# Attention stage of a six-stage block: rotary multiplies read PSUM on VectorE, root by logarithm and exponential on ScalarE, value results taken up in pairs, and preparation steps moved in the expert stages

## The chip, the cores and the metric

The kernel runs on one core of a Trainium2 chip. The metric is the device time of one execution in microseconds; the kernel before takes 1040.69 us (median of three runs, 1040.30 to 1042.31). The engines are named as in the profile: PE (TensorE, matrix products), PEld (its weight loads), DVE (VectorE), ACT (ScalarE), POOL (GpSimd) and SP (SyncE, which issues the DMAs here). They run side by side and wait for each other through semaphores.

## What is computed

`x` has 8 sequences of 256 tokens with 128 channels. Six residual stages change it in turn:

```python
x = x + 0.5 * _L0_ffn_ref(_layernorm(x, axis=-1), ...)   # F0: 16 experts, top 2, and 2 shared units
x = x + _L0_attn_ref(_layernorm(x, axis=-1), ...)        # AT
x = x + 0.5 * _L0_ffn_ref(_layernorm(x, axis=-1), ...)   # F0 again
x = x + 0.5 * _L1_ffn_ref(_layernorm(x, axis=-1), ...)   # F1
x = x + _L1_attn_ref(_layernorm(x, axis=-1), ...)        # LA
x = x + 0.5 * _L1_ffn_ref(_layernorm(x, axis=-1), ...)   # F1 again
```

The change lies in F0 and AT. Attention, cut to what matters (8 heads of 128 channels, causal):

```python
q, k = _rope(_rmsnorm(q)), _rope(_rmsnorm(k))     # rmsnorm: x / sqrt(mean(x*x) + 1e-6)
# rope: [even*cos - odd*sin, even*sin + odd*cos], halves of the 128 channels
s = einsum('bhid,bhjd->bhij', q * mult, k * mult) - 1e30 * mask
o = einsum('bhij,bhjd->bhid', softmax(s), v)
return einsum('bhid,hdm->bim', o, wo)
```

## The kernel before

Every engine has a program written out by hand, in stage order F0, AT, F0, F1, LA, F1 (`_STAGES`). Within one engine instructions run in the order written; what crosses engines is a semaphore. Nothing else sets the order.

**F0** works on four chunks (`c`) of 512 tokens. In each chunk 18 units (`i`: two shared, 16 experts) pass through: PE `up` (two products of three 16-bit matmuls each, for 32-bit accuracy), ACT `silu`, DVE `hidden`, ACT `high_part`, POOL `low_part`, PE `down`. Other work is hung on unit numbers: the layer norm of the next chunk and its transposition (`begin`/`finish` on DVE, `scale_and_shift` on POOL, `normalise0` on ACT, `rows0` on PE into PSUM bank 7, `high0` on ACT, `low0` on DVE), the router (`logits`, `top_two`, `gates`, `turn_gates`), the way back of the previous chunk's result (`copy_result`, `turn_result`, `add_result`) and, right after, the same layer norm for the next stage's chunk `c - 1`. Bank 7 serves all of these in turn. The next stage's last chunk is prepared after the stage's end.

**AT** first multiplies the value and output weights of each head into one (`vo`: L879, split into two 16-bit parts by L947 and L1020), and prepares the last chunk (`prep_*`). Then come 16 rounds: 8 sequences by 2 groups (`g`) of 4 heads. A round's work is spread over four passes of `emit`, so that at any time one round projects (`proj_`), one turns (`turn_`), one scores (`core`) and one closes (`last_`). `h` runs over 4 heads, or over 4 projections `u` (q and k for two blocks of 128 tokens). The first three and last four passes are written out; the twelve between stand in a hardware loop (`eng.Fori`, L855) with addresses and semaphore values from registers.

For each `u`: PE `project` (banks 0 and 1 in turn), ACT `squares` (L969) and `copy_out` to `qn` (L974, tile `lent`), DVE `sums` (L1031). For each pair of `u`, POOL `scale` adds the epsilon (L1089) and raises 128x8 numbers to the power -0.5 (L1092). ACT `scale_q` (L983) multiplies q by that in four 128-column pieces. Then DVE `cosines` (L1042) and POOL `sines` (L1106, two halves) read `qn`; DVE `rotated` (L1051) adds the two; PE `turn` (L910) transposes to bank 3 and ACT `turned` (L991) copies out. For each head: PE `scores` (L918, L919; banks 4, 5), ACT `exps` (L960, L962), POOL `mask` (L1117), PE `values` (L928 to L930; bank 6 for even heads, bank 7 for odd), DVE `add_values`: a reciprocal of two row sums (L1059) and two multiply-adds into `x` (L1064). `values` of a head waits until the head before the last has been taken from its bank:

```python
pe.wait_ge(s("pv_taken"), nth(i, HG, h))
o = bank(6 + h % 2)
```

The second F0 begins when AT is over: its chunk 0 is normalised by `begin(puse, 0)`, `normalise0`, `rows0`, `high0`, `low0`, and then come `logits` and the first unit.

Of the kernel before, what the change touches and what calls it, by code (L numbers as in the profile page):

```python
# [30 lines left out]
HG = 4  # L31
# [66 lines left out]
def mr_no(stage, c):  # L98

    return sum(p not in ((1, 3), (3, 3)) for p in PREPS[:PREPS.index((stage, c))])  # L100


def macaron_kernel(nc, a, out):

    ctx = ExitStack()
    with ctx:
# [88 lines left out]
        qn = lent[:, :].rearrange("p (g u c) -> p g u c", g=2, u=4)  # L195
# [5 lines left out]
        rl = sb("rl", [P, 2, TPB])  # L201
        off[0] = 0
# [244 lines left out]
        def rows0(pe, puse, c, after):  # L447
# [5 lines left out]
            for k in range(TPC):  # L453
                last = nc.tensor.transpose(bank(7)[:, k * P:(k + 1) * P], xn[:, c * TPC + k, :], ident[:, :])
            last.then_inc(s("tp_ready"), 1)

        def f0_tensor(pe, use, puse):
            def up(c, i):
# [10 lines left out]
                if n >= 2:  # L469
                    wait_up_read(pe, n - 2)  # L470
                matmul3(pe, bank(2 + r), guh[:, u, us], gul[:, u, us], xTh[:, cs], xTl[:, cs]).then_inc(s("f0_u"), 1)
# [16 lines left out]
            def logits(c, after):  # L488
                pe.wait_ge(s("xT_ready"), XT0 + after)
                for k in range(TPC):  # L490
                    ts = slice((c * TPC + k) * P, (c * TPC + k + 1) * P)
                    last = matmul3(pe, bank(7)[:, k * E0:(k + 1) * E0], xTh[:, ts], xTl[:, ts], rwh[:, :], rwl[:, :])
# [16 lines left out]
            rows0(pe, puse, 0, None)  # L509
            if use == 0:  # L510
                pe.wait_ge(s("rw_split"), 1)
            logits(0, prep_no(puse, 0) + 1)
            for c in range(NC):
                q = use * NC + c
                ahead, behind_ = c + 1 < NC, c > 0
                for i in range(U0):
# [5 lines left out]
                    if c == 0 and i == 1:  # L522
                        turn_gates(0)
                    if ahead and i == 4:
                        rows0(pe, puse, c + 1, ("gT_copied", q + 1))
                    if ahead and i == 7:
                        logits(c + 1, prep_no(puse, c + 1) + 1)
                    if ahead and i == 10:
                        turn_gates(c + 1)
                    if behind_ and i == (12 if ahead else 4):  # L530
                        turn_result(c - 1, ("gT_copied", q + 2 if ahead else q + 1))
# [4 lines left out]
            turn_result(NC - 1, ("xT_ready", XT0 + prep_no(puse + 1, NC - 2) + 1))  # L536

        def f0_scalar(act, use, puse):
# [20 lines left out]

            def normalise0(stage_, c):  # L560
                act.wait_ge(s("mr_ready"), mr_no(stage_, c) + 1)
                for t in slots(c):
# [1705 lines left out]
```

## Time and profile before

| | us |
|---|---|
| median of three runs | 1040.69 |
| the profiled execution | 1040.46 |
| its span from first to last instruction | 1038.70 |
| F0, first time, to its last addition to `x` | 0 to 178.05 |
| AT, to its last addition to `x` | 178.05 to 423.07 |
| F0, second time, to its last addition | 423.07 to 600.33 |
| F1, LA, F1 | 600.33 to 1038.70 |

All numbers come from one profiled execution. Times are microseconds from the start of its span. The stage limits are the ends of the last DVE additions to `x` (L662 in F0, L1064 in AT). A group line names line, engine, operation and tiles; `arena`, `work`, `lent` and `atw` are large tiles cut into many buffers, so the line tells which buffer is meant. Of PE's time the record is busy from issue to modelled end, and the next matmul is issued before that.

### The profile page before, as it was taken

How to read it: one execution, taken by the hardware profiler on the slowest of the kernel's cores; microseconds unless marked ns; L12 is line 12 of the kernel's file. 1: busy time of each engine (PE TensorE's matmuls, PEld its weight loads, DVE VectorE, ACT ScalarE, POOL GpSimd, SP SyncE). 2: the span in 40 equal slices, each digit the busy share in tenths (PEclk: the TensorE clock that was granted, in tenths of full speed). 3: DMA queues.
4: the chain of work that ended last, by engine and by line, in shares of the span. 5: the costliest groups of instructions: out<-in, count | busy, mean ns of one | idle time of the engine just before them, and what ended most of it. 6: DMA issues, size and time to landing. Idle time of an engine off the chain costs nothing.

```text
span 1038.7 us, 18333 instructions
## 1 busy us (share of the span) xinstructions
PE 863.5 (83%) x5452; PEld 512.1 (49%) x5452; DVE 718.2 (69%) x1578; ACT 640.2 (62%) x1367; POOL 586.5 (56%) x625
## 2 busy tenths in 40 slices
PE   4999998588888888689898826878999999993586
PEld 2444444266666666444444314654555555552364
DVE  4877866578888887477776655944777777785573
ACT  4776665689888997467666633435666655562252
POOL 4766575599999999247566622730323233242263
PEclk9999999799999999899999956998999999996699
DMA  4843322000000000054322100007666676760001
GB/s 143 273 152 105 132 103 82 0 2 1 0 0 0 0 0 1 23 184 143 113 103 95 68 0 2 1 2 193 164 155 171 153 168 169 167 168 1 1 1 42
DMA packets 34867, 85.14 MB, mean 82 GB/s; under 512 B 4262, under 2 KB 21286, under 8 KB 30630
## 3 DMA queue, kind: packets, MB, share of 16 engines
q1 hardware_dynamic: 34796, 84.27, 28.9%
q8 instruction: 35, 0.57, 0.2%
q14 instruction: 36, 0.29, 0.1%
HBM read 78.62 MB, written 5.64 MB: 81 GB/s over the span
## 4 chain that ended last, share of the span: by engine, by line
PE 46%; DVE 15%; issue 14%; POOL 13%; ACT 8%; DMA 1%; DVEq 1%; ACTq 0%; POOLq 0%; SPq 0%
PE psum L1656 15%; POOL arena L1106 5%; PE psum L298 4%; PE psum L299 4%; PE psum L300 4%; PE psum L1645 3%; DVE psum L645 3%; DVE work L650 2%; POOL rq L1092 2%; ACT xn L563 2%; POOL rt L762 2%; PE psum L1256 1%; PE psum L918 1%; POOL rstd L352 1%; PE psum L485 1%
## 5 line engine op out<-in xcount | busy, mean ns | idle before, releaser
L762 POOL TENSOR_TENSOR rt<-work,rt 128x512 f16<-128x512 f32 x144 | 166.9, 1161 | 117.5 <-ACT rt L551 117.3
L1793 ACT ACTIVATE arena<-psum,shiftj 128x512 f32<-128x512 f32 (+31 forms) x272 | 119.3, 494 | 90.5 <-PE psum L1645 89.9
L1656 PE MATMUL psum<-arena,guh 128*128 128x512 f32 (+31 forms) x544 | 169.4, 435 | 2.0 <-DVE arena L1877 1.5
L1656 PEld LDWEIGHTS psum<-arena,guh 128*128 128x128 f32 x544 | 91.9, 191 | 67.5 <-issue 46.7
L645 DVE TENSOR_TENSOR psum<-work,psum 128x512 f32<-128x512 f32 x128 | 88.7, 693 | 51.3 <-ACT work L544 29.0
L544 ACT ACTIVATE work<-psum 128x512 f32<-128x512 f32 x144 | 85.0, 591 | 58.2 <-PE psum L300 57.6
L1106 POOL TENSOR_TENSOR arena<-lent,arena 128x256 f32<-128x256 f32 x128 | 118.6, 946 | 1.7 <-ACT lent L983 1.4
L298 PE MATMUL psum<-xTh,gul 128*128 128x512 f16 (+1 forms) x300 | 116.9, 390 | 0.0
L551 ACT ACTIVATE rt<-work 128x512 f16<-128x512 f32 x144 | 90.0, 625 | 39.6 <-DVE work L650 36.3
L299 PE MATMUL psum<-xTl,guh 128*128 128x512 f16 x288 | 112.3, 390 | 0.0
L300 PE MATMUL psum<-xTh,guh 128*128 128x512 f16 x288 | 111.7, 388 | 0.0
L1991 POOL TENSOR_TENSOR lent<-lent,work 128x472 f32<-128x472 f32 (+6 forms) x42 | 45.4, 1082 | 89.9 <-DVE arena L1877 89.6
L1877 DVE TENSOR_SCALAR arena<-arena 128x1542 f32<-128x1542 f32 (+16 forms) x68 | 50.5, 742 | 39.2 <-ACT arena L1793 38.5
L1051 DVE TENSOR_TENSOR arena<-work,arena 128x512 f32<-128x512 f32 x64 | 48.5, 758 | 35.7 <-issue 32.4
L650 DVE TENSOR_TENSOR work<-psum,gbuf 128x512 f32<-128x512 f32 x86 | 59.5, 692 | 18.5 <-DMA gbuf<-gdr 4.6
L1092 POOL TENSOR_TENSOR rq<-rms,neghalf 128x8 f32 (+1 forms) x32 | 67.4, 2107 | 5.2 <-POOL rms L1089 3.5
L910 PE MATMUL psum<-ident,arena 128*128 128x128 f32 x256 | 42.9, 292 | 31.3 <-DVE arena L1051 31.2
L1489 POOL TENSOR_TENSOR arena<-work,arena 128x512 f16<-128x512 f32 x32 | 44.1, 1398 | 43.5 <-ACT work L1365 43.1
L1897 DVE TENSOR_TENSOR work<-psum,atw 128x512 f32<-128x512 f32 (+10 forms) x96 | 53.4, 564 | 13.7 <-DMA atw<-wdr 6.8
L1042 DVE TENSOR_TENSOR work<-lent,arena 128x512 f32<-128x512 f32 x64 | 60.8, 950 | 2.6 <-ACT lent L983 2.6
L485 PE MATMUL psum<-rt,wd 128*128 128x512 f16 x144 | 54.6, 379 | 3.6 <-POOL rt L762 3.6
L482 PE MATMUL psum<-rt,wd 128*128 128x512 f16 x144 | 54.6, 379 | 0.0
(252 smaller groups left out, 2108.2 us busy)
## 6 DMA issues: line engine op xcount, KB each, us to landing
atw<-wdr SPq DMA_DIRECT2D x32, 1024.0 KB, 9.0
gbuf<-gdr SPq DMA_DIRECT2D x43, 512.0 KB, 3.7
work<-gdr SPq DMA_DIRECT2D x21, 512.0 KB, 3.8
wdr<-work SPq DMA_DIRECT2D x32, 128.0 KB
arena<-in_L_ffn_gate_up_w SPq DMA_DIRECT2D x4, 512.0 KB, 6.1
x<-in_L_attn_x SPq DMA_DIRECT2D x4, 256.0 KB, 6.1
arena<-in_L_ffn_down_w SPq DMA_DIRECT2D x4, 256.0 KB, 6.7
atw<-in_L_ffn_w SPq DMA_DIRECT2D x1, 1024.0 KB, 5.4
```

What stands on the lines that cost most here:

```text
L298: nc.tensor.matmul(o, ll, rh, start=True, stop=False)
L299: nc.tensor.matmul(o, lh, rl_, start=False, stop=False)
L300: return nc.tensor.matmul(o, lh, rh, start=False, stop=True)
L544: nc.scalar.activation(sg[:, n % 2, :], bank(n % 2), ACT.Silu, scale=1.0 / WSCALE).then_inc(s("f0_sg"), 1)
L551: nc.scalar.activation(hh[:, n % LAG, :], hT[:, n % 2, :], ACT.Copy).then_inc(s("f0_hh"), 1)
L645: nc.vector.tensor_tensor(bank(4), sg[:, r, :], bank(2 + r), ALU.mult).then_inc(s("f0_su"), 1)
L650: nc.vector.tensor_tensor(hT[:, r, :], bank(4), gring[p % RING0][:, (i - SH) % 2, :], ALU.mult).then_inc(s("f0_hT"), 1)
L762: nc.gpsimd.tensor_tensor(hl[:, n % LAG, :], hT[:, n % 2, :], hh[:, n % LAG, :], ALU.subtract).then_inc(s("f0_hl"), 1)
L1092: nc.gpsimd.tensor_tensor(rq[:, ds(j, 1), 2 * t * HG:(2 * t + 2) * HG], rms[:, 2 * t:2 * t + 2, :].rearrange("p u h -> p (u h)"), neghalf[ ...
L1106: last = nc.gpsimd.tensor_tensor(rpB[:, u % 2, :].rearrange("p (h d) -> p h d", h=HG)[:, :, k * half:(k + 1) * half], qn[:, g, u, :].rearr ...
L1656: last = nc.tensor.matmul(pair(bank(4 + n % GR), lo, hi, len(PAIRS[i])), dxs[:, g // BPC % 2, int(right), g % BPC, jt, :], u, start=(m == ...
L1793: last = nc.scalar.activation(u, pair(bank(n % PR), lo, hi, len(PAIRS[i])), ACT.Relu, bias=shiftj[:, col:col + 1], scale=-1.0 if right els ...
```

## The change

In AT:

- The rotation reads the projections from PSUM: DVE does the cosine product (now L1059) and both sine halves (L1063) from bank 0 or 1, and POOL adds the two (`rotated`, L1120). ACT's copy to `qn` is gone. The factor of q is multiplied in after the rotation by POOL, one instruction per block of 128 tokens with the factor broadcast (`scale_q`, L1127).
- The power -0.5 is taken by ACT as `exp(-0.5 * ln(ss + eps))` on 128x8 numbers (`norms`), with a table set that has both functions.
- `add_values` runs for two heads at a time: one reciprocal of four row sums over banks 6 and 7, then four multiply-adds, and `pv_taken` counts per bank.
- The hardware loop is written out (`at_steps`), with constants for semaphores and addresses.
- The last chunk of AT is prepared in its pass 0, the second F0's chunk 0 in passes 16 and 17 (bank 3), and `vo` is folded in two halves through bank 7 in the first F0's last chunk.

In F0: `rows0`, `logits`, `turn_gates`, `turn_result` and their partners stand two or three units later; the next stage's chunk `c - 2` is transposed at unit 2 of chunk `c`, where its chunk `c - 1` was transposed at unit 17; in the last chunk chunk 1 and chunk 2 follow each other, at units 2 and 11.

```diff
@@ F0, PE @@
-                    if ahead and i == 4:
+                    if c >= 2 and i == 2:
+                        rows0(pe, puse + 1, c - 2, ("f0_added", q - 1))
+                    if ahead and i == 6:
                         rows0(pe, puse, c + 1, ("gT_copied", q + 1))
...
-                    if behind_ and i == (17 if ahead else 9):
+                    if not ahead and i == 11:
                         rows0(pe, puse + 1, c - 1, ("f0_added", q))
+                    if use == 0 and not ahead and i == 13:
+                        fold_tensor(pe, 0, ("xT_ready", XT0 + prep_no(puse + 1, c - 1) + 1))
+                    if use == 0 and not ahead and i == 16:
+                        fold_tensor(pe, 1, ("vo_split", 1))
...
+            if use == 0:
+                turn_result(NC - 1, ("vo_split", 2))
@@ AT, ACT @@
-                def copy_out(u):
-                    b, g, j = proj_
-                    act.wait_ge(s("rot_ready"), nth(j, QKU, u))
-                    nc.scalar.activation(qn[:, g, u, :], bank(u % 2), ACT.Copy).then_inc(s("qn_ready"), 1)
...
+            def norms(j, t):
+                n = j * TPB + t
+                act.wait_ge(s("ss_ready"), j * QKU + 2 * t + 2)
...
+                nc.scalar.activation(rms[:, 2 * t:2 * t + 2, :], ss[:, 2 * t:2 * t + 2, :], ACT.Ln,
+                                     bias=rmseps[:, 0:1]).then_inc(s("rms_ready"), 1)
+                act.wait_ge(s("rms_ready"), n + 1)
+                nc.scalar.activation(rq[:, j, 2 * t * HG:(2 * t + 2) * HG], rms[:, 2 * t:2 * t + 2, :].rearrange("p u h -> p (u h)"),
+                                     ACT.Exp, scale=-0.5).then_inc(s("rq_ready"), 1)
@@ AT, DVE @@
+            def rotation(j, u):
+                n = j * QKU + u
+                dve.wait_ge(s("sq_ready"), n + 1)
+                if n >= 2:
+                    dve.wait_ge(s("rot_ready"), n - 1)
+                o = bank(u % 2).rearrange("p (h d) -> p h d", h=HG)
...
+                nc.vector.tensor_tensor(a, o, cs, ALU.mult)
+                half = HD // 2
+                for k in range(2):
+                    to, of = slice(k * half, (k + 1) * half), slice((1 - k) * half, (2 - k) * half)
+                    last = nc.vector.tensor_tensor(b[:, :, to], o[:, :, of], sn[:, :, to], ALU.mult)
+                last.then_inc(s("rp_ready"), 1)
...
+            def add_values(due):
+                i, h1 = due
+                if h1 % 2 == 0:
+                    return
+                m = (i * HG + h1) // 2
+                dve.wait_ge(s("pv_ready"), 2 * m + 2)
+                nc.vector.reciprocal(rl[:, :, :], psum[:, 6:8, :].rearrange("p r (t c) -> p r t c", t=TPB)[:, :, :, C]).then_inc(
+                    s("rl_ready"), 1)
+                dve.wait_ge(s("rl_ready"), m + 1)
+                for r in range(2):
+                    if m or r:
+                        dve.wait_ge(s("pv_taken"), 2 * m + r)
...
@@ AT, POOL @@
+            def rotated(j, u):
+                n = j * QKU + u
+                pool.wait_ge(s("rp_ready"), n + 1)
+                if j:
+                    pool.wait_ge(s("tr_ready"), n - QKU + 1)
+                nc.gpsimd.tensor_tensor(qr[:, u, :], rpA[:, u % 2, :], rpB[:, u % 2, :], ALU.add).then_inc(s("rot_ready"), 1)
+            def scale_q(j, t):
+                pool.wait_ge(s("rq_ready"), j * TPB + t + 1)
+                pool.wait_ge(s("rot_ready"), j * QKU + 2 * t + 1)
+                v = qr[:, 2 * t, :].rearrange("p (h d) -> p h d", h=HG)
+                r = rq[:, j, 2 * t * HG:(2 * t + 1) * HG].unsqueeze(2).broadcast_to([P, HG, HD])
+                nc.gpsimd.tensor_tensor(v, v, r, ALU.mult).then_inc(s("qs_ready"), 1)
```

A quarter of a round, one projection and one head, stands so on DVE before, in the loop (`qn` lies in `lent`, the rotated rows in `arena`):

```order
L1042 TENSOR_TENSOR work<-lent,arena 128x512
L1030 REGISTER_ALU
L1031 TENSOR_REDUCE ss<-work 128x4
L1058 REGISTER_ALU
L1059 RECIPROCAL rl<-psum 128x2
L1061 REGISTER_ALU
L1064 SCALAR_TENSOR_TENSOR x<-psum,rl,x 128x128 x2
L1048 REGISTER_ALU
L1051 TENSOR_TENSOR arena<-work,arena 128x512
```

and half a round now, two projections and then two heads:

```order
L1059 TENSOR_TENSOR work<-psum,arena 128x512
L1063 TENSOR_TENSOR arena<-psum,arena 128x4x64 x2
L1070 TENSOR_REDUCE ss<-work 128x4
L1059 TENSOR_TENSOR work<-psum,arena 128x512
L1063 TENSOR_TENSOR arena<-psum,arena 128x4x64 x2
L1070 TENSOR_REDUCE ss<-work 128x4
L1080 RECIPROCAL rl<-psum 128x4
L1088 SCALAR_TENSOR_TENSOR x<-psum,rl,x 128x128 x4
```

Per projection DVE has gained the two sine halves and lost the addition, all its multiplies read PSUM, and the multiply-adds of two heads follow each other.

On POOL half a round of the loop reads so before:

```order
L1089 TENSOR_SCALAR rms<-ss 128x8
L1092 TENSOR_TENSOR rq<-rms,neghalf 128x8
L1106 TENSOR_TENSOR arena<-lent,arena 128x4x64 x2
L1117 AFFINE_SELECT arena<-arena 128x2x128
L1106 TENSOR_TENSOR arena<-lent,arena 128x4x64 x2
L1117 AFFINE_SELECT arena<-arena 128x2x128
```

and so now:

```order
L1120 TENSOR_TENSOR arena<-work,arena 128x512
L1127 TENSOR_TENSOR arena<-arena,rq 128x512
L1133 AFFINE_SELECT arena<-arena 128x2x128
L1120 TENSOR_TENSOR arena<-work,arena 128x512
L1133 AFFINE_SELECT arena<-arena 128x2x128
```

The power and the addition of epsilon have left POOL, the sine halves too; it adds and scales 512 columns at a time.

At the end of AT, DVE had before (the last head, then the layer norm of the second F0's chunk 0):

```order
L1064 SCALAR_TENSOR_TENSOR x<-psum,rl,x 128x128 x2
L708 BN_STATS stats<-x 128x6 x4
L327 BN_AGGR mv<-stats 128x2 x4
L656 TENSOR_TENSOR xTl<-psum,xTh 128x512
L673 COPY logit<-psum 128x64
```

and has now:

```order
L477 BN_STATS stats<-x 128x6 x4
L327 BN_AGGR mv<-stats 128x2 x4
L1080 RECIPROCAL rl<-psum 128x4
L1088 SCALAR_TENSOR_TENSOR x<-psum,rl,x 128x128 x4
L1080 RECIPROCAL rl<-psum 128x4
L1088 SCALAR_TENSOR_TENSOR x<-psum,rl,x 128x128 x4
L1080 RECIPROCAL rl<-psum 128x4
L1088 SCALAR_TENSOR_TENSOR x<-psum,rl,x 128x128 x4
L1080 RECIPROCAL rl<-psum 128x4
L1088 SCALAR_TENSOR_TENSOR x<-psum,rl,x 128x128 x4
L471 TENSOR_TENSOR xTl<-psum,xTh 128x512
L713 COPY logit<-psum 128x64
```

The statistics have moved ahead of the last eight heads; only the last step of the preparation still follows the last head.

## Rows read from the trace of the kernel before

**Rows 1.** Busy time, eight rounds: us, then PE, PEld, DVE, ACT, POOL (instructions), clock.

```profile
231.00:341.72 110.72, 95.68 (x593) 71.59 (x592) 91.55 (x193) 99.21 (x241) 107.68 (x129) 1.00 0.00 0
```

**Rows 2.** The chain that ended last, 285 to 315 us: start, length, what.

```profile
286.14 2.18 POOL rq L1092
...
313.82 2.18 POOL rq L1092
```

**Rows 3.** Groups of instructions, 231 to 342 us: count, busy us, mean ns, idle before.

```profile
L1106 POOL TENSOR_TENSOR arena<-lent,arena 128x256 f32<-128x256 f32 x64 | 59.3, 946 | 0.0
L1092 POOL TENSOR_TENSOR rq<-rms,neghalf 128x8 f32 x17 | 36.4, 2141 | 3.2 <-POOL rms L1089 2.5 <-ACT lent L974 0.7
...
L983 ACT ACTIVATE lent<-lent,rq 128x128 f32<-128x128 f32 x64 | 20.5, 390 | 4.6 <-POOL rq L1092 4.6
```

**Rows 4.** Timeline, 285 to 301 us: start, length, instruction, idle before.

```profile
285.30 0.15 DVE L1059 RECIPROCAL rl<-psum 128x2 f32<-128x2 f32 x1
...
285.57 0.61 DVE L1064 SCALAR_TENSOR_TENSOR x<-psum,rl,x 128x128 f32 x2
...
286.10 0.68 DVE L1051 TENSOR_TENSOR arena<-work,arena 128x512 f32<-128x512 f32 x1
...
286.70 0.69 DVE L1042 TENSOR_TENSOR work<-lent,arena 128x512 f32<-128x512 f32 x1
...
286.91 0.65 PE L910 MATMUL psum<-ident,arena 128*128 128x128 f32 x4 [0.52 <-DVE arena L1051]
...
287.40 0.38 PE L298 MATMUL psum<-atw,xTl 128*128 128x512 f16 x1
...
287.60 0.60 ACT L991 ACTIVATE arena<-psum 128x512 f32<-128x512 f32 x1 [0.30 <-PE psum L910]
...
288.70 0.59 PE L918 MATMUL psum<-arena 128*128 128x256 f32 x2
...
289.35 0.39 PE L928 MATMUL psum<-arena 128*128 128x129 f32 x2
...
289.80 0.39 PE L930 MATMUL psum<-arena 128*128 128x129 f32 x2
```

**Rows 5.** Single lines: duration ns min/median/max, first and last start, forms.

```profile
L650 DVE TENSOR_TENSOR work<-psum,gbuf x86: 690/692/693, 25.5 to 593.6; 128x512 f32<-128x512 f32 x86
L1042 DVE TENSOR_TENSOR work<-lent,arena x64: 677/950/1222, 193.8 to 410.6; 128x512 f32<-128x512 f32 x64
L701 DVE SCALAR_TENSOR_TENSOR wd<-arena,wd x9: 415/561/1194, 10.9 to 49.9; 128x256 f16<-128x256 f32 x9
L1991 POOL TENSOR_TENSOR lent<-arena,work x6: 1266/1272/1277, 720.7 to 892.8; 128x512 f32<-128x512 f32 x6
```

**Rows 6.** Timeline, 165 to 200 us: the end of F0 and the start of AT.

```profile
177.16 1.95 PE L879 MATMUL psum<-atw 128*128 128x128 f32 x16
177.36 0.69 DVE L662 SCALAR_TENSOR_TENSOR x<-psum,x 128x512 f32<-128x512 f32 x1 [3.72 <-PE psum L506]
...
186.09 0.59 PE L298 MATMUL psum<-atw,xTl 128*128 128x512 f16 x1 [2.75 <-DVE atw L1020]
...
187.61 0.60 ACT L969 ACTIVATE work<-psum 128x512 f32<-128x512 f32 x1 [2.33 <-issue]
...
188.31 0.69 DVE L1031 TENSOR_REDUCE ss<-work 128x4 f32<-128x512 f32 x1 [2.45 <-ACT work L969]
```

**Rows 7.** Timeline, 405 to 441 us: the end of AT and the second F0's start.

```profile
422.46 0.61 DVE L1064 SCALAR_TENSOR_TENSOR x<-psum,rl,x 128x128 f32<-128x128 f32 x2
...
430.28 0.69 DVE L656 TENSOR_TENSOR xTl<-psum,xTh 128x512 f16<-128x512 f32 x1 [5.66 <-ACT xTh L569]
...
431.37 0.59 PE L298 MATMUL psum<-xTh,gul 128*128 128x512 f16 x1
```

**Rows 8.** PE's waits, 60 to 178 us, then 440 to 600 us: total, times, longest.

```profile
PE psum L454 <- ACT xn L563: 4.6, 3, 1.7
...
PE psum L454 <- ACT xn L563: 10.9, 5, 4.0
```

More of the change, by code:

```diff
@@ L98, in mr_no @@
 def mr_no(stage, c):
-    return sum(p not in ((1, 3), (3, 3)) for p in PREPS[:PREPS.index((stage, c))])
+    return sum(p != (3, 3) for p in PREPS[:PREPS.index((stage, c))])
 def macaron_kernel(nc, a, out):
@@ L445, in wait_up_read, with rows0 @@
                 eng.wait_ge(s("f0_su"), gated_before(n) + 1)
-        def rows0(pe, puse, c, after):
+        def rows0(pe, puse, c, after, b=7):
             i = prep_no(puse, c)
@@ L470, in up @@
                     wait_up_read(pe, n - 2)
+                if use and c == 0 and i == 1:
+                    pe.wait_ge(s("logit0_out"), use * NC + 1)
                 matmul3(pe, bank(2 + r), guh[:, u, us], gul[:, u, us], xTh[:, cs], xTl[:, cs]).then_inc(s("f0_u"), 1)
@@ L718, in f0_vector @@
                 low_weights(0)
-            low0(puse, 0)
-            top_two(0)
+            low0(dve, puse, 0, 7 if use == 0 else 3)
+            top_two(0, 7 if use == 0 else 3)
             if use == 0:
@@ new lines, in at_steps, with fold_tensor @@
+        def at_steps(emit):
+            for k in range(AT_ROUNDS + 3):
+                emit(k, *(r if 0 <= r < AT_ROUNDS else None for r in (k - 3, k - 2, k - 1, k)))
+        def behind(last, core, h):
+            rnd, hh_ = (last, h + 2) if h < 2 else (core, h - 2)
+            return None if rnd is None else (rnd, hh_)
+        def fold_tensor(pe, half_, after):
+            if half_ == 0:
+                pe.wait_ge(s("ld_vo"), 32)
+            pe.wait_ge(s(after[0]), after[1])
+            for h in range(HG):
+                hs = slice((half_ * HG + h) * HD, (half_ * HG + h + 1) * HD)
+                last = nc.tensor.matmul(bank(7)[:, h * C:(h + 1) * C], rawvo[:, 0, hs], rawvo[:, 1, hs], start=True, stop=True)
+            last.then_inc(s("vo_psum"), 1)
@@ new lines, in fold_scalar, with fold_vector @@
+        def fold_scalar(act, half_):
+            act.wait_ge(s("vo_psum"), half_ + 1)
+            nc.scalar.activation(voh[:, half_ * CHUNK:(half_ + 1) * CHUNK], bank(7), ACT.Copy, scale=WSCALE).then_inc(s("hi_vo"), 1)
+        def fold_vector(dve, half_):
+            dve.wait_ge(s("hi_vo"), half_ + 1)
+            hs = slice(half_ * CHUNK, (half_ + 1) * CHUNK)
+            nc.vector.scalar_tensor_tensor(vol[:, hs], bank(7), WSCALE, voh[:, hs], ALU.mult,
+                                           ALU.subtract).then_inc(s("vo_split"), 1)
@@ L1066, in add_values, with emit @@
                     last.then_inc(s("pv_taken"), 1)
+            begin0(dve, puse, NC - 1)
+            finish0(dve, puse, NC - 1)
+            def emit(k, last_, core, turn_, proj_):
                 for h in range(HG):
-                    if rotation(turn_, proj_, h):
-                        cosines(*rotation(turn_, proj_, h))
-                    if proj_:
-                        sums(h)
+                    if proj_ is not None:
+                        rotation(proj_, h)
+                        sums(proj_, h)
@@ L1072, in emit @@
                     if behind(last_, core, h):
                         add_values(behind(last_, core, h))
-                    if rotation(turn_, proj_, h):
-                        rotated(*rotation(turn_, proj_, h))
-            at_loop(dve, emit)
-            dve.wait_ge(s("pv_taken"), 2 + AT_ROUNDS * HG)
+                    if k == 0 and h == 3:
+                        low0(dve, puse, NC - 1, 3)
+                    if k == AT_ROUNDS and h == 2:
+                        begin0(dve, puse + 1, 0)
+                        finish0(dve, puse + 1, 0)
```

534 lines of the change are left out of this document (238 added, 296 removed).

## The prediction

> **What bounds the kernel now.** I read the busy time by stretch first. Eight rounds of attention take 110.72 us, so a round takes 13.84; in each POOL is busy for 107.68/8 = 13.46, ACT for 12.40, PE for 11.96 and DVE for 11.44 [rows 1]. The chain of waits gives the same period from one power to the one two rounds later, (313.82 - 286.14)/2 = 13.84, and the power itself is on that chain [rows 2]. So attention runs at POOL's pace, with 13.84 - 13.46 = 0.4 us over its work. The groups say with what: 64 sine halves take 59.3 us and 17 powers 36.4 [rows 3]. The sine halves average 946 ns, while 128x512 additions of the same type on POOL elsewhere take 1272 [rows 5], or 636 for half the columns: something lengthens them. DVE's cosine products, which read two buffers of SBUF at the same time, spread from 677 to 1222 ns, and DVE's multiplies with one input in PSUM stay within 690 to 693 [rows 5]. I take it that the two engines hold each other up where DVE reads SBUF twice.
>
> At both ends of attention a chain of small steps stands alone. From the first F0's last addition (ends at 178.05) to the first projection (186.09) 8.0 us pass [rows 6]; from the last addition of a head (423.07) to the second F0's first unit (431.37) 8.3 [rows 7].
>
> **A round of the changed kernel, engine by engine.** POOL loses sine halves and powers and keeps (107.68 - 59.3 - 36.4)/8 = 1.5 us [rows 1, 3]. It gains six 512-column instructions per round, four additions and two scalings, at 1.27 [rows 5]: 1.5 + 7.6 = 9.1. No DVE instruction of the round reads SBUF twice any more, so I use the undisturbed 1.27.
>
> ACT loses the four-piece scalings, 20.5/8 = 2.6, and four copies; it gains four instructions of 128x8, for which I have no row. An upper bound is the 0.39 of a 128-column one [rows 3]. Without counting the copies it is 12.40 - 2.6 + 1.6 = 11.4 at most, with no long work added.
>
> DVE. Instructions follow each other after 0.60 us where they last 0.68 (286.10 to 286.70 [rows 4]), so 0.08 of a duration overlaps. A cosine product from PSUM costs 0.69 - 0.08 = 0.61, a sine half 0.415 - 0.08 = 0.34 (a 256-column instruction of two inputs, undisturbed [rows 5]), a sum over squares 0.60. Per projection 0.61 + 0.68 + 0.60 = 1.89. For two heads: 0.27 from the reciprocal to the first multiply-add (285.30 to 285.57), 0.61 for each two multiply-adds [rows 4], and some 0.15 because the second two wait for the first: 1.64. A round: 4 x 1.89 + 2 x 1.64 = 10.8.
>
> PE does what it did: a projection or a value projection 0.65 (two stand between 287.40 and 288.70), scores 0.65 (288.70 to 289.35), value products 0.67 (first to third 0.45, and one more step), a turn 0.49 (286.91 to 287.40) [rows 4]. A round: 4 x (0.65 + 0.65 + 0.67 + 0.49) + 2 x 0.65 = 11.1.
>
> **The chain that closes on itself.** Value products of an even head now wait until DVE has taken the head of that bank, which comes with its neighbour. On PE that wait has the turn and the next projection queued behind it, and DVE waits for that projection's squares. Step by step: DVE to PE 0.13 (286.78 to 286.91), value products 0.67, turn 0.49, projection two steps of 0.22 and 0.38 to its end = 0.81, to ACT 0.04 (287.56 to 287.60), squares 0.60 [rows 4], ACT to DVE 0.10 (188.21 to 188.31 [rows 6]), rotation 1.29, sum 0.60, reciprocal 0.27, multiply-adds of the first bank 0.61. Together 5.6 for two heads, 11.2 a round.
>
> So three limits lie within 4%: chain 11.2, PE 11.1, DVE 10.8. The round cannot be shorter than 11.2, and it will be longer, since each hold-up on one engine is passed on. POOL alone kept 0.4 over its work; I add as much: 11.6. The upper end is twice that for each of two colliding limits, 11.2 + 1.2 = 12.4. Sixteen rounds: 16 x (13.84 - 11.6) = **35.8 us less** (42 to 23).
>
> What speaks against it is that DVE now reads PSUM twelve times more a round. In the rows, a 512-column multiply from PSUM lasts 0.691 and the shortest from SBUF 0.677 [rows 5], 14 ns apart. The Trainium skill (VectorE: DVE Perf Modes, section "The TRN2 errata — SBUF-src ops pay a fixed extra latency per instruction") gives VectorE 58 cycles over the columns from SBUF and 120 from PSUM at 0.96 GHz, 65 ns more. By that rule, as an estimate from that page, the chain's three PSUM multiplies per two heads would cost 0.2 more, 0.4 a round and 6 us in all. The trace doesn't agree with it, and the sum goes by the trace.
>
> **The ends.** At the start the last chunk's layer norm and the fold leave the path, and the first projection follows the last transposition of F0. The table load stays on ACT ahead of the first squares; I take 7.5 of the 8.0. At the end the last step from `low0` (430.28) to the first unit (431.37) stays, 1.1 [rows 7]; statistics, scaling and transposition come earlier, beside the last heads. 8.3 - 1.1 = 7.2. Together **14.7 less** (8 to 15).
>
> **F0 pays some of it.** The fold comes to the first F0: 1.95 us of PE [rows 6], plus two hand-overs of bank 7, in which PE waits. For a like hand-over, the transposition that waits for ACT's normalising, PE idled 4.6 us in 3 times [rows 8]: 1.5 each. 1.95 + 3.0 = 5.0. In the second F0 two preparations of the next stage now fall into the last chunk, 9 units apart, behind the result's way back in the same bank. The mean wait there is 10.9/5 = 2.2, the longest 4.0 [rows 8]. Steps moved two units later give others more time, so this may be nothing. I take 2.2 (0 to 4). Together **7.2 more** (2 to 9). The hardware loop written out takes register instructions from the engines' queues; no row prices it, and the 0.4 above holds it.
>
> **Sum.** -35.8 - 14.7 + 7.2 = -43.3. On the profiled execution's own 1040.46 that is 997.2; the median of three is 1040.69, 0.02% away, so 997.
>
> **Rivals.**
> - *Reading PSUM holds DVE up.* The rows allow 692 - 677 = 15 ns for each of twelve multiplies [rows 5], 0.2 a round and 3 us in all; were it enough to make the round 12.0, it would be 16 x 0.4 = 6 more, 1003. Against it stand 86 multiplies that never left 690 to 693 ns. 6%. This is where the rule of the Trainium skill named above would lead, and by that page alone it would be 1003 as well.
> - *POOL remains longest.* No row shows a POOL multiply with a factor broadcast along the columns. At twice 1.27, POOL has 9.1 + 2.5 = 11.6, and with 0.4 the round is 12.0; as q's turn waits for it, up to 12.3: 16 x 0.7 = 11 more, 1008. 10%.
> - *The limits add up.* Half of PE's work in scores or its wait for `turned` falls into each chain: 12.4 to 13.2 a round, 1010 to 1023. For it: PE idles only some 0.5 us a round. Against: scores stand in front of the value products on PE and can run while DVE works. 11%.
> - *Slower: POOL lengthens DVE's multiplies.* If DVE's PSUM multiplies with a factor in SBUF were held up by POOL as the cosines are, by up to 1.222 - 0.677 = 0.55, and the halves like L701 by up to 0.78 each, a projection would cost 2.1 more, DVE's round 10.8 + 8.4 = 19.2, and the kernel 997 + 16 x 8.0 = 1125. It decides for slower from 14.3 a round, 0.87 more per projection, since 16 x 2.7 eats the 43. At the medians of these rows (0.27 + 2 x 0.15 = 0.57) it would be 13.5 a round and 1027. Against it: L650 runs beside POOL all through F0 and never varies. 5%, of which 1% ends level.
> - *The change doesn't shorten the round below the chain, and F0 pays nothing:* 11.2 a round and 2 us in F0, 985 to 989. 8%.
>
> **Chances and range.** The forecast, 989 to 1003, has 60%. The bounds of the round (11.2 to 12.4) are -6 and +13, of F0 -5 and +2, of the ends up to +7, which don't fall together: 985 to 1014 holds the forecast, the first two rivals, the last and a third of the third. A measurement of this kernel tells 0.2% (2 us) from no change. Faster 0.95, same 0.01, slower 0.04.
>
> **What would show it.** Right: eight rounds in 90 to 95 us; POOL busy for about 9 of each round, DVE for about 11; the cosine multiply at 690 ns with no spread; DVE waiting twice a round for ACT's squares; under 2 us from the last head to the second F0's first unit; the first F0 ending some 5 us later than 178. Wrong: PSUM multiplies well over 692 ns; POOL's scaling over 2 us; a wait of DVE for POOL's additions; a round above 12.4; an F0 stage more than 10 us longer.

## Result and profile after

The changed kernel takes 985.25 us (median of four runs, 984.38 to 985.88), the kernel before 1041.50 on the same chip: a ratio of 0.9459, 95% interval 0.9442 to 0.9476. The profiled execution took 984.38, its span is 982.6. The forecast was 997 with a range of 985 to 1014. So direction and range hold, but the gain is 56 us where 43.3 were summed up, and the time lies at the range's lower end.

The balance, from the same marks in both traces (ends of the last additions to `x`; rounds from eight of them):

| stretch | before | after | difference | forecast |
|---|---|---|---|---|
| F0, first time, to its last addition | 178.05 | 179.09 | +1.0 | +5.0 |
| AT, sixteen rounds | 16 x 13.84 | 16 x 11.256 | -41.3 | -35.8 |
| AT, what remains (start, first and last passes) | 23.6 | 16.0 | -7.6 | -7.5 |
| last head to the second F0's first unit | 8.3 | 1.2 | -7.1 | -7.2 |
| F0, second time, first unit to last addition | 168.96 | 168.78 | -0.2 | +2.2 |
| F1, LA, F1 | 438.4 | 437.5 | -0.9 | 0 |
| sum | | | -56.1 | -43.3 |

Busy time by engine in eight rounds, as in [rows 1] (columns: window, its length, then busy us and number of instructions of PE, PEld, DVE, ACT and POOL, granted clock, DMA share, GB/s):

```profile
244.13:334.18 90.05, 89.70 (x594) 70.40 (x592) 81.69 (x210) 71.83 (x176) 69.24 (x81) 1.00 0.01 1
```

A round takes 90.05/8 = 11.256 us. PE is busy for 11.21 of it, DVE for 10.21, ACT for 8.98, POOL for 8.65. POOL, which set the pace before, now stands idle for a quarter of the round, and PE for almost nothing. The chain of waits says the same; where [rows 2] goes through POOL's power, this one never leaves PE (250 to 262 us; shares by line, then start, us, what):

```profile
by line: PE psum L945 16.6%; PE psum L935 14.6%; PE psum L299 14.4%; PE psum L300 12.6%; PE psum L298 12.6%; PE psum L957 7.6%; PE psum L958 7.5%; PE psum L959 7.4%; PE psum L946 7.4%; issue 0.4%
...
251.07 0.43 PE psum L945 x2
...
252.40 0.44 PE psum L935 x4
252.83 0.21 PE psum L298
253.05 0.22 PE psum L299
253.26 0.22 PE psum L300
253.48 0.04 issue
253.52 0.70 PE psum L945 x2
```

The groups of instructions in the same eight rounds answer to [rows 3] and [rows 5] (count | busy, mean ns | idle before and what ended it):

```profile
L1120 POOL TENSOR_TENSOR arena<-work,arena 128x512 f32<-128x512 f32 x32 | 40.7, 1273 | 0.6
L1063 DVE TENSOR_TENSOR arena<-psum,arena 128x256 f32<-128x256 f32 x66 | 24.6, 414 | 0.0
L1059 DVE TENSOR_TENSOR work<-psum,arena 128x512 f32<-128x512 f32 x32 | 21.9, 686 | 7.2 <-ACT work L999 7.2
L1127 POOL TENSOR_TENSOR arena<-arena,rq 128x512 f32<-128x512 f32 x16 | 16.7, 1043 | 0.0
L1133 POOL TENSOR_SCALAR_AFFINE_SELECT arena<-arena 128x256 f32<-128x256 f32 x33 | 13.5, 408 | 21.3 <-ACT arena L991 11.9 <-PE psum L935 8.5
```

The cosine product from PSUM (L1059) lasts 686 ns on average and stays between 679 and 692, where the one from SBUF before spread up to 1222. POOL's addition keeps its undisturbed 1273. Before the 32 cosine products DVE waits 7.2 us in all for ACT's squares: it has time to spare, as the waits from 215 to 350 us (twelve rounds; us in total, times, longest) say too, twice a round. The second line is a wait of PE's weight load, once a round:

```profile
DVE work L1059 <- ACT work L999: 10.9, 24, 0.5
PEld psum L945 <- ACT arena L1016: 6.4, 12, 0.5
```

So not all of PE's busy time is work. The usual spacings of its matmuls (0.216 us for 512 or 256 columns, 0.11 for 128) add up to 10.93 us a round. Once a round the scores of the first head (L945) wait for ACT's copy of the last turned projection (L1016), with a single projection between the turn and them: in the chain above, 0.70 in place of 0.43 and the 0.04 of "issue" before it, 0.31 us together. The 0.02 that is left falls on the value products.

The end of the first F0 and the start of attention, which before were 8.0 us apart [rows 6]:

```profile
177.21 1.28 ACT L981 ACT_TABLE_LOAD   x1
...
178.15 0.63 PE L298 MATMUL psum<-atw,xTl 128*128 128x512 f16 x1
...
178.40 0.69 DVE L702 SCALAR_TENSOR_TENSOR x<-psum,x 128x512 f32<-128x512 f32 x1 [3.69 <-PE psum L542]
```

The first projection starts at 178.15, 0.94 us ahead of the end of F0's last addition (178.40 + 0.69). The table load lies beside the transposition of F0's result and delays nothing. And the other end, which took 8.3 us before [rows 7]:

```profile
373.93 1.25 DVE L1088 SCALAR_TENSOR_TENSOR x<-psum,rl,x 128x128 f32<-128x128 f32 x4
375.33 0.69 DVE L471 TENSOR_TENSOR xTl<-psum,xTh 128x512 f16<-128x512 f32 x1
...
376.39 0.38 PE L298 MATMUL psum<-xTh,gul 128*128 128x512 f16 x1
```

From the last multiply-add (ends at 375.18) to the first unit 1.2 us are left.

Two questions remain: why the round came out without the 0.4 us that I added for limits close together, and why F0 paid almost nothing.

### The profile page after: what moved, and what is told of

Read it like the earlier page. It is cut to its first block, busy times and chain, and to the rows that moved or that the text cites. A ratio compares the mean times of both kernels' runs of the same rounds, so it can differ in the third digit from the quotient of the medians.

```text
span 982.6 us, 17044 instructions
## 1 busy us (share of the span) xinstructions
PE 849.9 (86%) x5452; PEld 507.4 (52%) x5452; DVE 692.8 (71%) x1606; ACT 584.1 (59%) x1244; POOL 509.4 (52%) x533
## 4 chain that ended last, share of the span: by engine, by line
PE 59%; DVE 15%; issue 9%; ACT 7%; POOL 7%; DMA 1%; DVEq 1%; POOLq 0%; SPq 0%; ACTq 0%
PE psum L1677 16%; PE psum L298 6%; PE psum L300 5%; PE psum L299 5%; PE psum L1666 4%; PE psum L945 3%; DVE psum L690 3%; DVE work L695 3%; PE psum L935 2%; POOL rt L797 2%; PE psum L1277 1%; PE psum L946 1%; POOL rstd L352 1%; PE psum L521 1%; PE psum L957 1%
## 5 line engine op out<-in xcount | busy, mean ns | idle before, releaser
L594 ACT ACTIVATE work<-psum 128x512 f32<-128x512 f32 x144 | 84.6, 588 | 32.7 <-PE psum L300 32.5
L1120 POOL TENSOR_TENSOR arena<-work,arena 128x512 f32<-128x512 f32 x64 | 81.5, 1273 | 5.9 <-DVE arena L1063 4.1
L1510 POOL TENSOR_TENSOR arena<-work,arena 128x512 f16<-128x512 f32 x32 | 44.0, 1397 | 42.7 <-ACT work L1386 42.3
L521 PE MATMUL psum<-rt,wd 128*128 128x512 f16 x144 | 55.5, 385 | 10.4 <-POOL rt L797 10.2
L518 PE MATMUL psum<-rt,wd 128*128 128x512 f16 x144 | 55.2, 383 | 0.9 <-ACT rt L601 0.9
L519 PE MATMUL psum<-rt,wd 128*128 128x512 f16 x144 | 55.3, 384 | 0.0
L1059 DVE TENSOR_TENSOR work<-psum,arena 128x512 f32<-128x512 f32 x64 | 43.9, 686 | 15.9 <-ACT work L999 15.9
L298 PEld LDWEIGHTS psum<-xTh,gul 128*128 128x128 f16 (+1 forms) x300 | 29.7, 99 | 38.8 <-DVE psum L690 7.5
L1133 POOL TENSOR_SCALAR_AFFINE_SELECT arena<-arena 128x256 f32<-128x256 f32 x64 | 26.2, 409 | 42.3 <-ACT arena L991 27.4
```

The source lines that it names most:

```text
L298: nc.tensor.matmul(o, ll, rh, start=True, stop=False)
L521: nc.tensor.matmul(o, wd16[:, 0, u, :], hl[:, h, :], start=False, stop=(i == U0 - 1), skip_group_check=True).then_inc(s("f0_down"), 1)
L594: nc.scalar.activation(sg[:, n % 2, :], bank(n % 2), ACT.Silu, scale=1.0 / WSCALE).then_inc(s("f0_sg"), 1)
L1120: nc.gpsimd.tensor_tensor(qr[:, u, :], rpA[:, u % 2, :], rpB[:, u % 2, :], ALU.add).then_inc(s("rot_ready"), 1)
```

## Experiments: what sets the round

Theory 1: PE's own work sets the round, and nothing is added to it. Theory 2: the closed chain of the prediction (pair of heads, turn, projection, squares, rotation, sum, pair). Theory 3: limits that lie close together hold each other up.

**r1, less PE work beside the chain.** The value projections do one product in place of three (the low parts are left out).

```diff
-                matmul3(pe, bank(2), xTh[:, tok], xTl[:, tok], voh[:, cols], vol[:, cols]).then_inc(s("v_ready"), 1)
+                nc.tensor.matmul(bank(2), xTh[:, tok], voh[:, cols], start=True, stop=True).then_inc(s("v_ready"), 1)
```

> The changed kernel with one product in place of three in each value projection (the two products with low parts are left out): 4 x 0.216 = 0.86 us less of PE a round, none of it on the closed chain of the prediction. Theory 1 (PE's own work sets the round): 11.26 - 0.86 = 10.4 a round, 16 x 0.86 = 13.8 less, 971. Theory 2 (the closed chain of 11.2 sets it): the round stays at 11.2, 984 to 985.

One run: 979.10, and a round of 10.97. Neither theory is right alone. Taking 0.86 us from PE shortens the round by 0.29: PE's sequence, its one wait included, is the bound of the changed kernel, and 0.29 below it stands another limit. The chain of waits of this kernel shows which (start, us, what):

```profile
276.08 0.44 PE psum L935 x4
276.52 0.22 PE psum L298
276.73 0.22 PE psum L299
276.95 0.23 PE psum L300
277.18 0.02 issue
277.20 0.61 ACT work L999
277.81 0.02 issue
277.83 0.69 DVE work L1059
278.52 0.66 DVE arena L1063 x2
279.19 0.59 DVE ss L1070
279.78 0.10 DVE rl L1080
279.88 0.02 issue
279.90 0.62 DVE x L1088 x2
280.52 0.14 issue
280.66 0.46 PE psum L957 x2
281.12 0.22 PE psum L958 x2
281.34 0.22 PE psum L959 x2
281.56 0.44 PE psum L935 x4
```

This is the closed chain, step by step: turn, projection, squares, cosine, sine halves, sum, reciprocal, the first bank's multiply-adds, value products, and the next turn. It takes 281.56 - 276.08 = 5.48 us for two heads, 10.97 for a round, where the prediction had 5.6 and 11.2.

**r2 and r3, more DVE work on the chain and beside it.** The sum over the squares is done twice, for odd projections (r2, shown) or for even ones (r3, `u % 2 == 0`); the extra result goes to a place that nobody reads.

```diff
+                if u % 2:
...
+                    nc.vector.tensor_reduce(spare[:, :], sq[:, u % 2, :].rearrange("p (h d) -> p h d", h=HG), AX,
+                                            ALU.add).then_inc(s("spare"), 1)
                 nc.vector.tensor_reduce(ss[:, u, :], sq[:, u % 2, :].rearrange("p (h d) -> p h d", h=HG), AX,
                                         ALU.add).then_inc(s("ss_ready"), 1)
```

> The changed kernel with the sum over the squares done twice for the odd projections of a round, whose rotation lies on the closed chain of the prediction: 2 x 0.60 = 1.2 us more of VectorE a round, 11.4 in all. Theory 1 (no closed chain, VectorE's work against PE's): 11.4 to 11.5 a round, 988 to 989, the same as with the even ones. Theory 2 (closed chain): 2 x (5.6 + 0.6) = 12.4 a round, 1003. Theory 3 of the prediction's margin (close limits add 0.4): 11.8, 994.

> The same with the even projections of a round, which are not on the closed chain. Theory 1: 11.4 to 11.5 a round, 988 to 989. Theory 2: the chain stays 11.2 and VectorE's work of 11.4 sets the round, 11.4, 988. Theory 3 (close limits add 0.4): 11.8, 994.

Measured, one run each: 1000.32 with the odd ones and 987.57 with the even ones. Eight rounds of r2, then of r3, with the columns as above:

```profile
250.25:347.49 97.24, 93.31 (x595) 71.87 (x594) 91.20 (x225) 73.61 (x176) 69.11 (x81) 1.00 0.00 1
```

```profile
244.66:335.48 90.82, 90.50 (x594) 71.31 (x592) 89.69 (x225) 71.84 (x176) 69.16 (x81) 1.00 0.01 1
```

The same instructions, placed on the chain, make the round 97.24/8 = 12.155: 10.97 + 2 x 0.60 = 12.17. Beside the chain they make it 90.82/8 = 11.35, with DVE busy for 98.8% of it. So the chain is there and has the length that r1 showed, DVE at almost full load costs 0.1 us, and theory 3 falls (it wanted 11.8). PE's wait for ACT's copy keeps its 0.31 us a round in r1, r2 and r3, whatever DVE has to do.

**p1, more POOL work.** POOL's addition is done twice for odd projections, the first time to a place that nobody reads.

```diff
+                if u % 2:
...
+                    nc.gpsimd.tensor_tensor(spare[:, :], rpA[:, 1, :], rpB[:, 1, :], ALU.add).then_inc(s("spare"), 1)
                 nc.gpsimd.tensor_tensor(qr[:, u, :], rpA[:, u % 2, :], rpB[:, u % 2, :], ALU.add).then_inc(s("rot_ready"), 1)
```

> The changed kernel with GpSimd's addition done twice for the odd projections of a round: 2 x 1.27 us more of GpSimd, 8.65 + 2.54 = 11.19 a round, as much as PE has. Theory 1 (limits that lie close together don't add up): 11.26 to 11.35 a round, 985 to 987. Theory 3 of the prediction's margin (each costs 0.4): 11.7, 992. If GpSimd holds VectorE up where VectorE reads PSUM: cosine products above 0.69 us.

One run: 985.04. Eight rounds:

```profile
244.99:335.01 90.02, 89.70 (x594) 70.47 (x592) 81.67 (x209) 71.70 (x176) 87.69 (x98) 1.00 0.00 1
```

POOL goes from 69.24 to 87.69 us in eight rounds, 97% of the time, and the round stays at 11.253. DVE's busy time does not move (81.69 to 81.67): beside these instructions of DVE, POOL holds nobody up.

**c1, the rotation's input in SBUF.** The three products of the rotation read normalised rows in SBUF; all else is the changed kernel.

```diff
-                o = bank(u % 2).rearrange("p (h d) -> p h d", h=HG)
+                o = xn[:, TPC:2 * TPC, :]
```

> The changed kernel with the three products of the rotation reading normalised rows in SBUF in place of the projection in PSUM, so that VectorE reads SBUF twice, as before the change (the rotated values are no longer those of the projection). Theory of the prediction (VectorE and GpSimd hold each other up where VectorE reads SBUF twice): cosine products spread from 0.68 to 1.2 us, GpSimd's additions rise above 1.27; at the medians of the rows before 0.57 us more for each projection, 2.3 a round, 12.5 a round, 1005. Rival (the spread before had another cause): 0.68 us with no spread, additions at 1.27, 11.26 a round, 985.

One run: 1030.81. A round takes 14.15 us, more than before the change (13.84). The groups in eight rounds of this kernel:

```profile
L1063 DVE TENSOR_TENSOR arena<-xn,arena 128x256 f32<-128x256 f32 x64 | 44.1, 727 | 0.0
L1120 POOL TENSOR_TENSOR arena<-work,arena 128x512 f32<-128x512 f32 x32 | 40.6, 1268 | 16.9 <-DVE arena L1063 16.9
L1059 DVE TENSOR_TENSOR work<-xn,arena 128x512 f32<-128x512 f32 x33 | 31.1, 943 | 1.4
L1133 POOL TENSOR_SCALAR_AFFINE_SELECT arena<-arena 128x256 f32<-128x256 f32 x33 | 24.4, 738 | 10.4 <-ACT arena L991 10.4
L1127 POOL TENSOR_TENSOR arena<-arena,rq 128x512 f32<-128x512 f32 x16 | 23.8, 1489 | 0.0
```

Against the changed kernel the cosine product grows from 686 to 943 ns, a sine half from 414 to 727, POOL's scaling from 1043 to 1489 and its mask from 408 to 738. POOL's addition keeps 1268. DVE pays 0.26 + 2 x 0.31 = 0.88 us for each projection, 3.5 a round, and so becomes the bound itself (eight rounds, DVE busy for 98%):

```profile
260.68:373.89 113.21, 93.33 (x594) 71.92 (x594) 110.67 (x210) 74.90 (x176) 86.55 (x81) 1.00 0.00 1
```

The timeline shows who waits for whom (start, us, engine, line):

```profile
304.55 0.67 DVE L1070 TENSOR_REDUCE ss<-work 128x4 f32<-128x512 f32 x1
304.71 1.27 POOL L1120 TENSOR_TENSOR arena<-work,arena 128x512 f32<-128x512 f32 x1 [0.69 <-DVE arena L1063]
305.31 1.22 DVE L1059 TENSOR_TENSOR work<-xn,arena 128x512 f32<-128x512 f32 x1
305.93 1.49 POOL L1127 TENSOR_TENSOR arena<-arena,rq 128x512 f32<-128x512 f32 x1
306.45 1.80 DVE L1063 TENSOR_TENSOR arena<-xn,arena 128x256 f32<-128x256 f32 x2
```

The cosine product starts at 305.31, while POOL's addition runs until 305.98, and ends 0.54 us late; POOL's scaling begins at 305.93 under the cosine product and ends 0.45 late. The addition keeps its length: it waits for the rotation (L1063) and so begins while DVE sums (L1070), with one input from SBUF. The Trainium skill ("SBUF — State Buffer", section "Who interferes with whom") states this as a rule: a VectorE instruction with two inputs in SBUF contends with a GpSimd instruction that reads SBUF, and whichever begins first goes through while the other waits. The rows agree: 0.54 is about what was left of the addition (0.67).

The expectation had taken 0.57 us for each projection from the medians of before, and longer additions; 0.88 came, and the additions did not grow. Here three products of DVE meet POOL, where before it was one.

So without reading PSUM the rest of the change gives no shorter round, but a longer one than before.

**a1, the pair undone.** Each head has its own reciprocal and gives its bank back.

```diff
-                if h1 % 2 == 0:
-                    return
-                m = (i * HG + h1) // 2
-                dve.wait_ge(s("pv_ready"), 2 * m + 2)
-                nc.vector.reciprocal(rl[:, :, :], psum[:, 6:8, :]...)
+                n, r = i * HG + h1, h1 % 2
+                dve.wait_ge(s("pv_ready"), n + 1)
+                nc.vector.reciprocal(rl[:, r, :], bank(6 + r)...)
...
-                for r in range(2):
```

> The changed kernel with the results taken up head by head: a reciprocal for each head and the bank released after its own head. Theory 1 (PE's own work sets the round, VectorE has 1.0 us of each round to spare): VectorE's work grows by 2 x 0.27 to 10.75 a round, the round stays at 11.26 to 11.3, 985 to 986. Theory 2 of the prediction (the pair closes a chain of 11.2): the chain opens, but PE's 11.2 stays: 984 to 986. Rival (VectorE is the bound in truth and the reciprocal counts): 11.8 a round, 994.

Measured: 984.04, ratio 0.9439 (0.9416 to 0.9461), the changed kernel within its interval. The round is 11.233. In eight rounds (243.60 to 333.46 us) DVE is busy for 83.50 us, against 81.69 in the changed kernel: 1.8/8 = 0.23 more a round, and nobody waits for it. The pair saves DVE work where DVE isn't the bound: it gains nothing here.

**u1, the loop alone.** The kernel before with its hardware loop written out.

```diff
-            with eng.Fori(0, BATCH - 2) as b:
+            for b in range(BATCH - 2):
```

> The kernel before with its loop over the sequences of attention written out and nothing else. If the registers and branches of the loop cost nothing beside GpSimd's work: 1041, no change. If the 0.4 us by which a round exceeds GpSimd's work is the loop's: 12 rounds x 0.4 = 5 less, 1036.

Measured: 1043.12, ratio 1.0007 (0.9991 to 1.0023), no change. Its rounds take 13.745 us, 0.09 less than before; in the kernel before the middle sine halves of a round follow those of the last one after 13.92 and 13.75 us by turns, 0.17 for each turn of the loop over two rounds. That is 1 us over the twelve rounds in the loop, less than these runs can tell. The loop is not where the 2.58 us a round went.

## Experiments: what F0 paid

Lengths of the chunks in us, from the first `silu` of a chunk to the first of the next, the last one to the `silu` of its last unit:

| | first F0, chunks 0 to 3 | second F0, chunks 0 to 3 |
|---|---|---|
| before | 43.75, 38.49, 39.12, 35.32 | 41.24, 41.47, 40.73, 35.32 |
| after | 40.66, 36.58, 38.97, 40.59 | 39.43, 36.89, 40.58, 41.48 |
| f1, fold in attention | 41.93, 36.58, 38.96, 37.60 | 39.43, 36.89, 40.59, 41.55 |
| f2, later preparation | 42.17, 36.58, 38.95, 36.04 | 39.56, 36.88, 40.58, 38.53 |
| f3, earlier units | 42.22, 36.54, 38.81, 40.57 | 42.14, 37.63, 40.57, 40.42 |
| b1, both and earlier shift | 42.26, 36.58, 37.01, 34.33 | 39.25, 36.87, 38.38, 35.90 |

The last chunk did become longer, by 5.3 and 6.2 us; the earlier ones paid it back. (Chunk 0 of the first F0 lies between 40.7 and 42.3 in kernels that do the same there.)

In the last chunk of the changed kernel's second F0 the waits are (us in total, times, longest):

```profile
ACT xn L460 <- POOL nmr L489: 7.2, 2, 3.9
DVE psum L690 <- ACT work L594: 6.4, 3, 4.5
DVE work L686 <- ACT work L594: 5.6, 1, 5.6
```

ACT stands in front of its normalising until POOL has scale and shift, 7.2 us in two times, with the units' `silu` (L594) queued behind it, and DVE waits for that. So there is a second candidate beside the fold.

**f1, the fold in attention.** It goes to the first pass of attention, on banks 4 and 5, which nobody uses there yet; `fold_scalar` and `fold_vector` move with it.

```diff
-                    if use == 0 and not ahead and i == 13:
-                        fold_tensor(pe, 0, ("xT_ready", XT0 + prep_no(puse + 1, c - 1) + 1))
-                    if use == 0 and not ahead and i == 16:
-                        fold_tensor(pe, 1, ("vo_split", 1))
...
                         project(proj_, h)
+                    if k == 0 and h < 2:
+                        fold_tensor(pe, h)
```

> The changed kernel with the fold (value and output weights) moved from the last chunk of the first F0 to the first round of attention, where PE has idle time, on banks 4 and 5. Theory of the prediction (the fold costs F0 5.0 us, through two hand-overs of bank 7): 3 to 5 us less than the changed kernel, 980 to 982. Rival (the last chunk is long because ScalarE waits for GpSimd's scale and shift, 3.3 us there and 3.9 us in the second F0, which has no fold): at most the fold's own 1.95 us of PE, 983 to 985, and the last chunk of the first F0 stays near 39 us.

Measured: 982.22, ratio 0.9416 (0.9393 to 0.9438). The first F0's last chunk goes from 40.59 to 37.60, and attention's rounds stay as they were. The fold costs 3.0 us in F0, 3.0 less in all: more than its PE work (1.95), less than the 5.0 of the prediction. Of the two hand-overs of bank 7 that the prediction had at 1.5 each, the trace of the changed kernel shows one: the fold (L888) waits once, 1.4 us, for the last step of the preparation before it (L471).

**f2, the preparation at other units.** In the last chunk POOL's scale and shift comes one unit earlier, the steps after it one unit later.

```diff
-                    if behind_ and i == (17 if ahead else 9):
+                    if behind_ and i == (17 if ahead else 8):
                         scale_and_shift(pool, puse + 1, c - 1)
...
-                    if not ahead and i == 9:
+                    if not ahead and i == 10:
                         normalise0(act, puse + 1, c - 1)
```

> The changed kernel; in the last chunk of both F0 GpSimd's scale and shift comes one unit earlier, and normalising, its transposition, the copies and the fold one unit later. Theory of the prediction (hand-overs of bank 7 cost, not the normalising): no change, 984 to 986. Rival (ScalarE's wait for scale and shift, 3.3 and 3.9 us, holds the units up): 3 to 3.5 us less in each F0, 978 to 979.

Measured: 975.19, ratio 0.9357 (0.9333 to 0.9382). The last chunks lose 4.6 and 3.0 us. In the second F0's last chunk ACT's wait for scale and shift falls from 7.2 us in two times to 3.9 in one, 3.3 for the 3.0 that the chunk gains: this wait held the units up. The edit moves both ends of the wait, and in the first F0 the fold too; b1 below moves scale and shift alone in other chunks. (The profiled run of this kernel was 7.7 us above its median, so only the chunks are read from it. They give 7.5 of the 10.1 us between the medians; where the rest lies is open.)

**f3, the units of before in chunks 0 and 1**, for this step and the nine that belong to it (normalising, the copies, router and gates).

```diff
-                    if ahead and i == 6:
+                    if ahead and i == (4 if c < 2 else 6):
                         rows0(pe, puse, c + 1, ("gT_copied", q + 1))
...
```

> The changed kernel with the steps of the next chunk's preparation in chunks 0 and 1 of both F0 back at the units of the kernel before (two units earlier). If the later units are what chunks 0 and 1 won (3.1 and 1.9 us in the first F0, 1.8 and 4.6 in the second): 11 us more, 996. If chunk 1 won because the next stage's preparation left it: only chunk 0's 4.9 us come back, 990. If neither depends on the units: 985.

Measured: 989.13, ratio 0.9490 (0.9464 to 0.9516), 3.9 more than the changed kernel, though the intervals of the two ratios overlap; the chunks say more. The second F0 loses 2.7 us in chunk 0 and 0.7 in chunk 1. But chunk 1 stays far below before (36.54 for 38.49, 37.63 for 41.47): its gain hardly hangs on the units. Two things remain different there: the next stage's preparation (normalising and transposition), which left chunk 1 for later ones, and the way back of the previous chunk's result, which stands two units later. I take it for the first; no run parts the two. In the first F0 the units make no difference that these runs can tell.

**b1, a version that beats both.** The edits of f1 and f2, and POOL's scale and shift one unit earlier in chunks 1 and 2 too.

```diff
-                    if behind_ and i == (17 if ahead else 9):
+                    if behind_ and i == (16 if ahead else 8):
                         scale_and_shift(pool, puse + 1, c - 1)
```

> Both earlier edits together (the fold in the first round of attention, the later preparation in the last chunk of F0), and GpSimd's scale and shift of the next stage one unit earlier in chunks 1 and 2 too (16 for 17), in front of which ScalarE waited 2.8 and 3.9 us at the beginning of chunks 2 and 3. If such waits hold the units up: the fold's 3.0, 4.6 and 3.0 of the later preparation less some 1.2 that both count, and 1 to 2 us for each of four chunks: 985.25 - 9.4 - 6 = 970, last chunks near 35 and 37 us. Rival (PE has other work in those 3 to 4 us, and the unit in front of which it is due matters little): 975 to 976, chunk 2 stays at 39.0 and 40.6 us.

Measured: 968.60 (966.71 to 969.65), ratio 0.9296 (0.9282 to 0.9310), 16.7 us less than the changed kernel. Chunks 2 become 2.0 and 2.2 us shorter, the last chunks 6.3 and 5.6. Busy times in the last chunks of the first F0, for the changed kernel, then for this one:

```profile
130.94:171.54 40.60, 37.14 (x182) 17.75 (x181) 25.81 (x45) 24.91 (x49) 24.93 (x27) 1.00 0.22 79
```

```profile
130.91:165.24 34.33, 34.33 (x166) 16.39 (x165) 24.99 (x44) 24.76 (x47) 23.95 (x25) 1.00 0.26 93
```

PE idles 3.5 us in the first and not at all in the second, which has the same units to do, without the fold. No wait of ACT for POOL's scale and shift is left among the largest there.

## Why the prediction was right, and where it was off

**POOL as the bound of before, and reading PSUM as the way out: right.** That the two engines hold each other up where DVE reads SBUF twice was inferred from spreads in [rows 3, 5]; c1 shows it by taking the one step back. The rival in which POOL lengthens DVE's multiplies from PSUM as well would have needed what c1 shows only for two SBUF inputs; with PSUM the cosine products stay at 679 to 692 ns, and at 678 to 692 with POOL busy for 97% (p1).

**The terms of a round.** POOL 9.1 forecast, 8.65 measured (the scaling with a broadcast factor takes 1.04 us, not 1.27; the rival of twice 1.27 falls). ACT at most 11.4, measured 8.98: I had left four copies of 0.58 in, and the 128x8 instructions take 0.29 and 0.21, not 0.39. DVE 10.8, measured 10.2. PE 11.1, measured 11.21; that the two agree is in part luck, as the turn was taken at 0.49 where its matmuls follow each other in 0.44, 0.2 too much a round, and the wait of 0.31 for ACT's copy was not in the sum. Closed chain 11.2, measured 10.97 (r1, r2).

**The 0.4 us on top: wrong, 16 x 0.35 = 5.5 us.** The step was "I add as much: 11.6", taken from POOL's round before. In the changed kernel the round is 10.93 us of PE's matmuls and 0.31 of one wait for ACT's copy, which is as long in r1, r2, r3, p1 and a1. Neither POOL at 97% (p1) nor DVE at 98.8% (r3) adds more than 0.1. So what comes on top of the longest engine's work here is one dependence in the program order, with a length of its own, and not the nearness of other limits; the dependence that closes on itself was in the sum as 11.2 already. Of the 0.4 over POOL's work before, 0.09 belong to the loop (u1); what the rest was is open.

**The rule of the Trainium skill on PSUM reads** ("VectorE: DVE Perf Modes", section "The TRN2 errata — SBUF-src ops pay a fixed extra latency per instruction", 65 ns more from PSUM) is not borne out: 679 ns for the shortest from PSUM in the changed kernel (686 on average), 680 for the shortest from SBUF in c1. The rival that rested on it falls.

**The signs.** Eight rounds in 90 to 95 us (90.05), POOL near 9 and DVE near 11 a round (8.65, 10.2), the cosine multiply at 690 ns without spread, two waits of DVE a round for squares, under 2 us to the second F0 (1.2): these came. The sixth, a first F0 that ends some 5 us later, did not (1.0 later). None of the signs against it came.

**The ends: right.** 7.6 and 7.1 for 7.5 and 7.2. The first projection came sooner than thought (9.0 us, not 7.5, between the two marks); the first and last passes, which are no full rounds, gained less.

**F0's share: the term was mis-sized, 6.4 us.** The step was "+7.2": it charged the last chunk of the first F0 with the fold and that of the second with two preparations, and set no gain of the moved steps against it. The last chunks did cost 5.3 and 6.2, but mostly by another mechanism than the hand-overs of bank 7: the fold is 3.0 of it (f1), with one such wait of 1.4, and the wait of ACT for POOL's scale and shift 4.6 and 3.0 (f2, part of which goes with the fold). Against that chunk 1 became 1.9 and 4.6 us shorter, by f3 hardly through the later units; that it was the preparation which left it is argued, not shown. Chunk 0 became 3.1 and 1.8 shorter, in the second F0 through the later units (f3).

**Range and sums.** The range took -6 for the round and -5 for F0 as not falling together; they came at -5.5 and -6.4, and 985.25 lies 0.25 us inside the lower end. That it still held is in part luck. Two slips in the sums had no effect: twice 0.4 for each of two limits is 1.6 and not the 1.2 in the upper end, and the price at which the fourth rival decides for slower (14.3 a round, 0.87 for each projection) leaves out the 0.4 that its 13.5 holds; with it, 0.78.

**Rivals.** The last rival, no round above the chain and little paid in F0 (985 to 989, given 8%), is nearest to what happened, though PE's sequence and not the chain sets the round. "The limits add up" (11%) is refuted by r2, r3 and p1.

## To carry to other kernels

Where DVE and POOL work side by side, let DVE's products read one operand from PSUM if it lies there anyway: in this kernel the round takes 11.26 us so, and 14.15 with both operands in SBUF. When several engines have nearly the same work per round, take the larger of the longest engine's sequence, with the waits that its own order forces on it (0.31 here), and the longest closed chain; in these runs nothing more than 0.1 came on top. When a step moves to another place, count what the place that it left gains, and look which engine queue it stands in front of there.

## What was not expected of the hardware

POOL multiplies 128x512 numbers by a factor broadcast along the columns in 1043 ns, while its addition of two full operands takes 1273: shorter, where I had feared longer. Whether the broadcast makes it so, or the multiplying, no run here shows. And where DVE and POOL contend, the wait does not show as idle time in front of the instruction but as its own duration (in c1 a cosine product of 680 ns lasts up to 1226): a spread of equal instructions is the sign to look for.
